# A transformer block's end: outputs turned with a centring matrix, and half of the state sums moved to GpSimd

### What is the reference?

```python
def _layernorm(x, axis=-1, eps=1e-05):
    m = jnp.mean(x, axis=axis, keepdims=True)
    v = jnp.var(x, axis=axis, keepdims=True)
    return (x - m) / jnp.sqrt(v + eps)

for _ in range(NUM_CYCLES):                      # 3 cycles, out starts as x
    tf = _coupling_net(out, cn_w1, ..., cn_b4)   # 128 -> 128 -> 64 -> 32 -> 1, gelu, sigmoid
    combined = 0.7 * gf + 0.3 * tf
    coupling = BASE_COUPLING + adaptive_range * (combined - 0.5) * 2.0
    out = out + coupling * _twist(out)
...
x = _layernorm(x + _L0_ffn_ref(x, ...), axis=-1)
```

### What was edited?

A constant matrix "centre", the identity less 1/128 everywhere, takes the identity's place when outputs are turned, so what arrives in PSUM has no mean. The turn of half 0 is then a matmul in place of a transpose, and gain_diag is made from centre. With the mean gone, f_shift and its VectorE operations leave, and ScalarE's eviction is a Copy with a scale instead of an Identity with scale and bias. GpSimd adds X into X0 for the four blocks of half 1 behind step 3, and TensorE turns that sum once instead of turning X0 and X. One more constant is loaded.

```diff
@@ -855,18 +855,18 @@
                 pe.wait_ge(X_done[f], 2 * CYCLES - 1)
                 pe.wait_ge((gelu1_done[1], gelu1_done[1], gelu2_done[0], gelu2_done[1])[f], 2 * CYCLES)
                 for t in range(4):
-                    mm = pe.transpose(back_chunk(f, t), chunk(X, f, t), ident[:, :])
+                    mm = pe.matmul(back_chunk(f, t), chunk(X, f, t), centre[:, :], start=True, stop=True)
                 mm.then_inc(n_["turned_back"], 1)
 
             def turn_states(f):
 
                 pe.wait_ge(tanh_done[f - 4], 2 * CYCLES)
+                pe.wait_ge(n_["late_sums_ready"], (f - 4) // 2 * 2 + 2)
                 if f == 7:
                     pe.wait_ge(n_["result_ready"], 1)
                 for t in range(4):
                     fresh = t == 0 or f == 7 and t == 2
-                    pe.matmul(back_chunk(f, t), chunk(X0, f, t), ident[:, :], start=fresh, stop=False)
-                    pe.matmul(back_chunk(f, t), chunk(X, f, t), ident[:, :], start=False, stop=False)
+                    pe.matmul(back_chunk(f, t), chunk(X0, f, t), centre[:, :], start=fresh, stop=False)
 
             def turn_product(f):
 
...
@@ -1082,12 +1082,11 @@
                 gelu2(u, 1)
 
             def store_normalized(f, chunks=range(4)):
-                act.wait_ge(n_["f_shift_done"], f + 1)
+                act.wait_ge(n_["f_rstd_done"], f + 1)
                 if f >= 4:
                     act.wait_ge(stored[f % 4], 32)
                 for t in chunks:
-                    a = act.activation(result[:, f % 4, t, :], back_chunk(f, t), ACT.Identity,
-                                       bias=f_shift[:, f, t:t + 1], scale=f_rstd[:, f, t:t + 1])
+                    a = act.activation(result[:, f % 4, t, :], back_chunk(f, t), ACT.Copy, scale=f_rstd[:, f, t:t + 1])
                 a.then_inc(n_["result_ready"], 1)
 
             copy_outputs(BATCH - 1)
...
@@ -1488,7 +1487,7 @@
                 dve.tensor_tensor(local_gain[:, :], gain_kept[:, :], turn_sign[:, :], ALU.mult)
                 dve.reciprocal(gain_inverse[:, :], gain_kept[:, :]).then_inc(n_["gains_ready"], 1)
                 dve.wait_ge(n_["gains_ready"], 4)
-                dve.tensor_scalar(gain_diag[:, :], ident[:, :], local_gain[:, :], None, ALU.mult).then_inc(n_["gain_diag_ready"], 1)
+                dve.tensor_scalar(gain_diag[:, :], centre[:, :], local_gain[:, :], None, ALU.mult).then_inc(n_["gain_diag_ready"], 1)
 
             def steady_ratio(h):
 
...
@@ -1545,16 +1544,12 @@
 
             def store_last():
 
+                dve.wait_ge(n_["f_rstd_done"], 8)
+                dve.wait_ge(stored[3], 32)
                 for t in range(2):
-                    last = dve.tensor_scalar(result[:, 3, t, :], back_chunk(7, t), f_mom[:, 7, t, 0:1],
-                                             f_rstd[:, 7, t:t + 1], ALU.subtract, ALU.mult)
+                    last = dve.tensor_scalar(result[:, 3, t, :], back_chunk(7, t), f_rstd[:, 7, t:t + 1],
+                                             None, ALU.mult)
                 last.then_inc(n_["last_ready"], 1)
-
-            def shift_of(f):
-
-                dve.wait_ge(n_["f_rstd_done"], f + 1)
-                dve.scalar_tensor_tensor(out=f_shift[:, f, :], in0=f_mom[:, f, :, 0], scalar=-1.0, in1=f_rstd[:, f, :],
-                                         op0=ALU.mult, op1=ALU.mult).then_inc(n_["f_shift_done"], 1)
 
 
             last_b = BATCH - 1
...
@@ -1581,24 +1576,11 @@
             add_states(2)
             add_states(3)
             half_cycle(4, 0)
-            stats_of(0)
-            add_turned(5, 1, 0)
-            stats_of(1)
-            shift_of(0)
-            add_turned(5, 1, 1)
-            stats_of(2)
-            shift_of(1)
-            add_turned(5, 1, 2)
-            stats_of(3)
-            shift_of(2)
-            add_turned(5, 1, 3)
-            stats_of(4)
-            shift_of(3)
-            for f in range(5, 8):
+            for j in range(4):
+                stats_of(j)
+                add_turned(5, 1, j)
+            for f in range(4, 8):
                 stats_of(f)
-                shift_of(f - 1)
-            dve.wait_ge(stored[3], 32)
-            shift_of(7)
             store_last()
 
         @block.gpsimd
...
@@ -1662,6 +1644,11 @@
                  ln_rstd[:, :], n_["ln_rstd_ready"])
 
 
+            for j in range(4):
+
+                block = lambda tile: block_of(tile, 1, j, leaves_spread(2 * CYCLES - 3))
+                pool.wait_ge(X_done[j], 2 * CYCLES - 2)
+                pool.tensor_tensor(block(X0), block(X0), block(X), ALU.add).then_inc(n_["late_sums_ready"], 1)
             for f in range(8):
 
                 pool.wait_ge(n_["f_moments_done"], f + 1)
...
@@ -1701,7 +1688,8 @@
     for mix, first in enumerate((3, 1, 2)):
         own[:, 0, mix] = place < first
         own[:, 1, mix] = place >= first
-    return dict(ident=np.eye(128, dtype=np.float32), trig=np.ascontiguousarray(trig), sel_s=sel_s, turn_sign=turn_sign,
+    return dict(ident=np.eye(128, dtype=np.float32), centre=np.eye(128, dtype=np.float32) - np.float32(1 / DIM),
+                trig=np.ascontiguousarray(trig), sel_s=sel_s, turn_sign=turn_sign,
                 future=masks, own=own)
 
 
```

More of the change, by code:

```diff
@@ L137, in block_kernel @@
         ident = sb("ident", [128, 128])
+        centre = sb("centre", [128, 128])
         ident16 = sb("ident16", [128, 128], BF16)
@@ L250, in block_kernel @@
         f_rstd = sb("f_rstd", [128, 8, 4])
-        f_shift = sb("f_shift", [128, 8, 4])
         result = sb("result", [128, 4, 4, DIM])
@@ L283, in block_kernel @@
                  "h3_done gelu3_done "
-                 "gain_diag_ready sums_ready turned_back f_stats_done f_moments_done f_var_done f_rstd_done f_shift_done result_ready last_ready").split()
+                 "gain_diag_ready sums_ready turned_back f_stats_done f_moments_done late_sums_ready f_var_done f_rstd_done result_ready last_ready").split()
         n_ = {n: sem(n) for n in names}
@@ L398, in _ @@
                      (gc_w3[:, :], "gc_w3"), (gc_b1[:, :], "gc_b1"), (gc_b2[:, :], "gc_b2"), (gc_b3[:, 0:1], "gc_b3"),
-                     (arange_in[:, :], "arange_in"), (turn_sign[:, :], "turn_sign"), (cn_w4[:, :], "cn_w4")]
+                     (arange_in[:, :], "arange_in"), (turn_sign[:, :], "turn_sign"), (centre[:, :], "centre"), (cn_w4[:, :], "cn_w4")]
             assert len(loads) == FFN_LOADS
@@ L1670, in _ @@
                 pool.tensor_tensor(f_rstd[:, f, :], f_var[:, f, :], minus_half[:, 0:4], ALU.pow).then_inc(n_["f_rstd_done"], 1)
-FFN_LOADS = 17
+FFN_LOADS = 18
 ORDER, TOKENS = ([128 * t + QUARTER * e + n for t in range(T) for e in quarters[t] for n in range(QUARTER)]
```

### What does the profiler show before the change?

One profiled execution on the slowest core, in us unless ns is written; L12 is line 12 of the kernel. 1 busy time (PEld: TensorE's weight loads), 2 busy tenths in 40 slices (PEclk: granted clock), 3 DMA queues, 4 the chain that ended last, 5 costly groups with the idle time before them and its releaser, 6 DMA issues.

```text
span 249.6 us, 11299 instructions
## 1 busy us (share of the span) xinstructions
PE 227.4 (91%) x4477; PEld 120.0 (48%) x4478; DVE 209.8 (84%) x799; ACT 216.6 (87%) x316; POOL 49.8 (20%) x95
## 2 busy tenths in 40 slices
PE   7559989999999999999999999898989999998970
PEld 2233555656646556556456465464623222223970
DVE  3899998999999999999999999833634887999992
ACT  2595989999999999999999999898857789886784
POOL 8010120311311113113111231120110000000772
PEclk9797999999999999999999999999999999999995
DMA  4305395183543544515605614471201656570145
GB/s 120 95 1 58 73 145 117 46 129 85 125 109 84 128 99 110 126 49 135 146 27 126 156 34 105 106 89 20 70 0 42 127 122 134 129 168 3 42 127 168
DMA packets 58253, 23.55 MB, mean 94 GB/s; under 512 B 42961, under 2 KB 56177, under 8 KB 58225
## 3 DMA queue, kind: packets, MB, share of 16 engines
q1 hardware_dynamic: 57936, 23.16, 42.6%
q10 hardware_dynamic: 288, 0.02, 0.1%
HBM read 4.96 MB, written 2.10 MB: 28 GB/s over the span
## 4 chain that ended last, share of the span: by engine, by line
PE 76%; DVE 10%; ACT 5%; issue 4%; DMA 2%; POOL 0%; ACTq 0%; DVEq 0%
PE O L661 12%; PE O L648 11%; PE S L780 9%; PE M L431 4%; PE M L696 4%; PE S L529 4%; PE S L519 3%; PE M L682 3%; PE S L574 3%; PE S L550 3%; PE O L668 3%; PE S L821 3%; DMA qk<-parts 2%; PE S L790 2%; ACT h L1049 2%
## 5 line engine op out<-in xcount | busy, mean ns | idle before, releaser
L959 ACT ACTIVATE probs_late<-S 128x1024 f32<-128x1024 f32 x64 | 62.3, 1028 | 6.3 <-PE S L550 4.8
L959 ACT ACTIVATE probs_past<-S 128x1024 f32<-128x1024 f32 x64 | 62.6, 1044 | 0.5 <-PE S L519 0.3
L648 PE MATMUL O<-probs_past,values 128*32 128x512 f32 x256 | 35.2, 619 | 5.5 <-DVE qk L1262 2.7
L1640 POOL TENSOR_TENSOR mixed<-values,own 128x120 f32<-128x120 f32 x32 | 15.8, 514 | 90.8 <-DVE values L1269 90.8
L661 PE MATMUL O<-probs_late,mixed 128*32 128x128 f32 x512 | 26.7, 279 | 0.0
L661 PE MATMUL O<-probs_late,values 128*32 128x128 f32 x512 | 26.0, 273 | 0.0
L1515 DVE SCALAR_TENSOR_TENSOR cY<-coup,ratio,Y 128x256 f32<-128x256 f32 x48 | 21.0, 479 | 4.9 <-ACT coup L1058 4.6
L780 PE MATMUL S<-X,cn_w 128*64 128x512 f32 x96 | 24.2, 607 | 0.0
L431 PE MATMUL M<-w_proj,xT_in 128*32 128x224 f32 x256 | 16.3, 375 | 2.9 <-issue 2.9
L959 ACT ACTIVATE probs_middle<-S 128x1024 f32<-128x1024 f32 x16 | 16.7, 1044 | 0.0
L1049 ACT ACTIVATE h<-S,cn_b 128x1024 f32<-128x1024 f32 x12 | 13.4, 1115 | 2.9 <-PE S L780 2.6
(11 more groups left out here) (174 smaller groups left out, 515.2 us busy)
## 6 DMA issues: line engine op xcount, KB each, us to landing
Y<-X SPq DMA_DIRECT2D x48, 128.0 KB, 2.4
xT_in<-in_xT SPq DMA_DIRECT2D x16, 128.0 KB, 2.5
x_res<-in_x SPq DMA_DIRECT2D x16, 128.0 KB, 2.3
out<-result SPq DMA_DIRECT2D x16, 128.0 KB, 1.9
qk<-parts SPq DMA_TRANSPOSE x16, 4.2
future_in<-in_future SPq DMA_DIRECT2D x1, 176.0 KB, 2.8
w_o<-in_w_o SPq DMA_DIRECT2D x2, 64.0 KB, 2.5
cn_w<-in_cn_w SPq DMA_DIRECT2D x2, 64.0 KB, 3.2
```

Source lines behind the costliest of these rows:

```text
L648: mm = pe.matmul(O[32 * g:32 * g + 32, :], values[p][:, 0, g, s, at:at + 32], probs_past[:, s, g, :], start=m == 0, stop=False)
L959: act.activation(dst, S[TILE_BUFFER[n]][:, :, :], ACT.Exp).then_inc(exp_done[n], 1)
L1640: last = pool.tensor_tensor(mixed[p][:, :, :, :, at:at + OUTROW].rearrange("p k g s d -> p k (g s) d"), values[p][:, t, :, :, PAD:PAD + OU ...
```

### How long did it take before?

| what | value |
|---|---|
| time, median of 3 runs | 251.57 us (251.42 to 251.74) |
| the profiled execution's own time | 251.43 us |
| its span | 249.6 us |
| PE busy | 227.4 us (91%) |
| ACT busy | 216.6 us (87%) |
| DVE busy | 209.8 us (84%) |
| POOL busy | 49.8 us (20%) |
| mean granted TensorE clock | 0.976 of full speed |

### Did it help?

Slower: a run takes 0.71% more time than it did.

The changed kernel takes 253.69 us (median of 6 runs, 252.99 to 253.97), the kernel before 251.71 us beside it (251.42 to 252.62): a ratio of 1.0071, 95% interval 1.0053 to 1.0090. It is slower by about 2 us. The profiled execution took 253.79 us with a span of 252.0 us; before it was 249.6 us.

A forecast was written before the change was run, and what follows sets the result against it. VectorE was taken as the limit from the third round, ScalarE's evictions in the last 8 us. 251.57 + 3.3 (adds) - 1.2 (tail) = 253.7 us; predicted 253.6 us, range 251.0 to 255.0 us.

The forecast's parts named there:

- The block: GpSimd's four 512-element adds beside a full VectorE each block it 0.6 to 1.0 us; 2.4 to 4.0 together, likeliest 3.3.
- The full VectorE: From the third round to the last 8 us, VectorE limits, busy 13.23 of 13.65 us, and absorbs no loss.
- The lock: During the adds, VectorE and GpSimd exclude each other at SBUF, stretching VectorE's operations that read two tiles; no separate size.
- The tail: In the last 8 us, TensorE's wait, eight shift operations and an eviction operand go: 0.4 to 1.4 us saved, likeliest 1.2.
- The matmul turns: The first turns become real matmuls instead of transposes: 0.2 us, hidden behind VectorE.

### Why was the prediction right?

The change was forecast to be slower, 253.6 us within 251.0 to 255.0 us, and 253.69 us was measured. The main cause is the one that was named: four adds on GpSimd of 512 elements each, in a stretch where VectorE has next to no idle time and its operations take two inputs from SBUF. Without the adds, and with all the rest of the change, the kernel took 250.25 us, 3.44 us less. With the adds alone, put into the kernel before, it took 255.15 us, 3.43 us more than before.

- The block, right in its kind and sized too low. From a GpSimd product of 120 elements, which cost VectorE about 0.2 us, an add was estimated to last 1.1 to 1.4 us and to block VectorE for 0.6 to 1.0 us of it, likeliest 3.3 us for all four. Measured: 1.45 to 1.64 us long, and 1.02, 1.02, 1.02 and 1.08 us blocked, 4.14 us in sum. Both lie above the ranges given. The slope between the two products named for it (385 to 396 ns for 120 elements, 462 ns for 160) gives 1.04 to 1.14 us, so the upper part of the estimated length had no row behind it.
- The full VectorE, nearly right. That nothing there takes up the loss held for 3.93 of the 4.14 us, which reached VectorE's first statistics of the end. But VectorE alone was not the limit before: the chain of waits ran over TensorE and ScalarE up to 241.2 us, and VectorE, 97% busy in this stretch, came right behind, with one wait of 0.28 us at the end. With the adds the chain runs over VectorE from 215 us on; in the changed kernel without them it does so only from 231 us.
- The lock, right. The Trainium skill (SBUF — State Buffer, "SBUF: two separate sides") describes a port pair that VectorE and GpSimd share, held by one of them for a whole instruction, where VectorE has two inputs in SBUF and GpSimd reads SBUF. The traces agree: with the adds moved to tiles that nobody else uses, a pair of cY, VectorE's product with two inputs in SBUF, still takes 1.89 us (kernel 254.04 us), and with fills of 0.84 us in their place it takes 0.87 us (kernel 250.29 us).
- The tail, right in its parts and sized a little low: 1.2 us were forecast, 0.4 to 1.4 us as a range. From the first statistics to the last eviction the profile shows 16.51 us before and 15.00 us after, so 1.51 us. With the adds alone, which halve TensorE's state turns too, these 16.51 us shrank to 16.01 us; about 1.0 us is left for the centring with its shorter evictions and missing shifts, and no run takes these apart. That ScalarE would then wait for VectorE and GpSimd came true: its evictions waited 4.3 us in all for the root, and the last four roots, 1.01 us each and one behind the other, set the end.
- The matmul turns, hidden as forecast, but sized too low and hidden only because VectorE is late. A block took 1.09 us in place of 0.59 us on the chain of waits, 0.5 us more where 0.2 us had been given, and in the kernel without adds the same turns left VectorE idle for 0.38 us. This is most of why the adds cost 3.44 us in the end and not 3.93 us: without them the tail takes 15.51 us and not 15.00 us.

The two sizes missed upwards on opposite sides and cancelled: 3.93 - 1.51 = 2.42 us between the two profiled executions, where 3.3 - 1.2 = 2.1 us was forecast. The medians differ by 1.98 us. That the forecast lies within 0.1 us of the result is in part this luck.

### What carries over to other kernels?

An idle GpSimd beside a full VectorE is no free engine: before an add is moved there, look in the trace for VectorE's operations with two inputs in SBUF beside a GpSimd operation that reads, and compare their minimum and their median. Here 189 against 383 ns, for one and the same VectorE operation of 40 elements, stood in the profile before the change. Work that only fills a tile cost nothing here. A sum of two tiles is better placed where VectorE idles, or perhaps where it reads PSUM or one input only. That was seen beside GpSimd's root and not tried with an add: VectorE's statistics from PSUM took 0.89 us beside the root and 0.88 us without, its aggregate of the statistics, with one input in SBUF, 0.38 us either way. And try the parts of a change apart: this one held about 1.5 us of gain (0.6 to 1.9 us by its interval) under 3.43 us of loss.

### What was not expected of the hardware?

- Of an add's 1.46 us only 1.02 us blocked VectorE, and the figure repeated to 0.01 us on other tiles. Most of the rest lies over the operation of VectorE that was already running: the row of the add starts at 217.55 us, inside the first cY of the pair (from 217.38 us, 0.48 us long), so 0.31 us of it lie there. The fourth add bears out that GpSimd is held up too: it meets a longer operation (0.68 us, from 225.19 us), shares 0.52 us with it and takes 1.64 us. Less the shared time, the two adds are nearly equal, 1.15 and 1.12 us.
- A fill of 888 elements took 0.84 us beside a full VectorE, the same as the fills of that size at the kernel's start.
- An eviction of 128x128 without the bias operand, as Copy in place of Identity, is shorter by a fifth. The rows of the groups by form, before and after:

```profile
L1089 ACT ACTIVATE result<-S,f_shift,f_rstd 128x128 f32<-128x128 f32 x26 | 9.9, 458 | 2.3 <-DVE f_shift L1556 2.2
```

```profile
L1089 ACT ACTIVATE result<-S,f_rstd 128x128 f32<-128x128 f32 x26 | 7.5, 367 | 4.5 <-POOL f_rstd L1657 4.3
```

458 against 367 ns is 91 ns for the operand and the other function together. The Trainium skill (ScalarE: Activation LUTs, "What ACT_TABLE_LOAD costs") gives about 93 ns for each per-partition operand of an activation; the trace agrees.
